# Attention and a gated scan in one launch: the transposes of the score maxima move ahead of a projection

## The chip, the cores and the metric

The kernel runs on one core of a Trainium2 chip. The metric is device time in microseconds for one execution, lower is better. Five engines work side by side, each through its own list of instructions, and they meet at semaphores: TensorE (PE in the profile), VectorE (DVE), ScalarE (ACT), GpSimd (POOL), and SyncE (SP), which here only issues DMAs. A waiting instruction holds up everything behind it on its engine.

## The reference

Two layers over x of 32 batches x 256 positions x 128 features, float32:

```
x = x + attention(layernorm(x))      # RMS norm, QKV, rotary position, 16 heads of 64,
                                     # 4 persistent keys, causal softmax, output projection
x = x + scan(layernorm(x))           # over the 32 batches in turn:
   f = sigmoid(xt @ wf.T + c @ uf.T + bf); i = sigmoid(...); g = tanh(...)
   c = f * c + i * g
   # then h = tanh(x @ wo.T + c_final @ uo.T + bo)
```

The softmax needs the largest score of each query. The kernel computes the scores twice: once in 16 bit with queries on the partitions, to find the maxima, and once in 32 bit with keys on the partitions, for the exponentials. The maxima must be transposed between the two, and that transpose is what the change moves.

## The kernel before

Everything runs in one software pipeline of 35 iterations j, one batch of 256 positions for each stage: in iteration j the kernel projects batch j, finds its maxima, attends with batch j - 1, divides and projects out batch j - 2, and runs the scan's gates for batch j - 3. Each iteration has eight slots s, one for each pair of heads. The order of every engine is written out by hand: a function `body(j, p)` for each engine, with a loop over s and one `if` after another. A call in one of these bodies is where the instruction stands on that engine, and the semaphores in the called function are all it waits for.

The steps that matter here, by their names:

- `project(j, p, s)` on TensorE (L1065, matmuls in L1078): six matmuls, which give queries and keys of pair s in one PSUM bank. It waits for `qk_read`, the rotation of the pair before.
- `rotate(j, s)` on VectorE (L832, two multiplications in L837 and L838). It waits for `qk_proj`, and for the exchange of two pairs earlier, whose buffer it takes.
- `swap(j, s)` on SP (L298, DMAs in L305): exchanges the odd and even rows of rope_b into rope_c. It waits for `qk_read` of its pair, and for GpSimd's sum of two pairs before.
- `rope_add` on GpSimd (L426, L430) sums both parts into qk; `hi` on ScalarE (L550, L555) makes the 16-bit copy qk_h.
- `scores_for_max(j, s)` on TensorE (L1104, L1117): scores of a pair in bank_sm; it stands three slots after the projection, so pairs 0 to 4 are done in slots 3 to 7 and pairs 5 to 7 in slots 0 to 2 of the next iteration. `maxima(j, s)` on VectorE (L840, L848) reduces them into `top`, four reductions, each followed by a read of the accumulator.
- `transpose_top(j, half)` on TensorE (L1121, L1125): two transposes of `top` for four pairs of heads, also into bank_sm. It waits for `max_done`, the maxima of the fourth pair. Half 0 is done in slot 7, half 1 in slot 3 of the next iteration.
- `copy_top(j, half)` on ScalarE (L579, L585): three copies from bank_sm to top_t. Before they are done, the next pair's `scores_for_max` may not overwrite the bank.
- `values` on TensorE (L1082, matmuls in L1097 and L1100) stands between the transposes and `scores_for_max` in slots 3 and 7.
- `scores_t` (L1129, L1142 to L1169) makes the second scores, ScalarE's exp (L570) the probabilities, `attend` (L1187) the product with the values, and `sums` (L1208) the row sums. VectorE's `invert` (L867, L871) takes their reciprocal in slot 1, SP stores it to DRAM (L312) and reads it back spread over partitions (L323, four DMAs between the exchanges of pair 2 and pair 3), and VectorE divides (L884) in slots 4 and 5.

Only the two halves' places change. Iteration 0 keeps TensorE's order in slot 7; in iteration 32 there is no projection any more.

Of the kernel before, what the change touches and what calls it, by code (L numbers as in the profile page):

```python
# [53 lines left out]
def build(nc, x, x_last, w_qkv_t, w_out_t, norm_w, pm_k, pm_v, ffn_w, ffn_b, bo_row, consts_f32, consts_cast,  # L54
# [9 lines left out]
    with ctx:  # L64
# [136 lines left out]
        def real(b):  # L201

            return not isinstance(b, int) or 0 <= b < NB
# [273 lines left out]
        def _(act):  # L477
# [16 lines left out]
            def load_batch(n):  # L494

                act.dma_start(x_sb[:, n, :].rearrange("p (q d) -> p q d", q=QT), x_d[:, n, :, :]).then_inc(ld_b[n % 4], 16)
# [169 lines left out]
            def body(j, p):  # L666
                a, b, c, d = real(j), real(j - 1), real(j - 2), real(j - 3)
                for s in range(NPAIR):
                    if s == 4 and real(j + 4):
                        load_batch(j + 4)  # L670
                    if s == 0 and d and j != NB + 1:
                        xt_high(j - 3)
                    if s == 1 and d and j - 3 == NB - 1:
                        gate_tanh_last(j - 3)
                    elif s in (1, 2) and d and j - 3 < NB - 1:
                        gate_tanh(j - 3, s - 1)
                    if s < 2 and j == 1:
                        end_values(s)
                    if s in (3, 4) and b:
                        value_copy(j - 1, s - 1)  # L680
                    if s == 3 and j == NB:
                        act.wait_ge(S["v_done"], 4 * (j - 1) + 3)
                        act.dma_start(v_sb[0:NPM, 0, DI // 2:DI], pm_v[:, DI // 2:DI]).then_inc(v_pm[1], 16)
                    if s == 5 and real(j + 1):
                        h_high(j + 1, 1 - p)
                    if s == 6 and a:
                        value_copy(j, 0)
                    if s == 7 and a:
                        value_copy(j, 1)
                    if s == 7 and c and j < NB:  # L690
                        second_norm(j - 2)
                    if b:
                        exp(j - 1, s)
                    if s == 0 and c:
                        raw_copy(j - 2, p, PV_AT[0])
                    if s == 0 and j == NB + 1:
                        second_norm(j - 3)
                        xt_high(j - 3)
                        pre_copy(FIN_SBUF[0])
                        pre_copy(FIN_SBUF[1])  # L700
                    if s == 3 and j == NB + 1:
                        pre_copy(FIN_SBUF[2])
                        pre_copy(FIN_SBUF[3])
                    if s in (2, 4, 5, 7) and b:
                        raw_copy(j - 1, 1 - p, PV_AT[s])
                    if s == 2 and b:
                        copy_top(j - 1, 1)
                    if s == 6 and a:
                        copy_top(j, 0)
                    if s == 0 and b:  # L710
                        hi(j - 1, NPAIR - 1)
                    if s >= 1 and a:
                        hi(j, s - 1)
                    if s == 1 and b:
                        end_keys(j - 1, 1)
                    if s == 6 and a:
                        end_keys(j, 0)
                    if s == 3 and real(j + 1):
                        first_norm(j + 1)
                    if s == 5 and d:  # L720
                        state_high(j - 3)
                    if j == 0 and s == 2:
                        end_high()
                    if j == 0 and s == 4:
                        mask_cast()
                    if isinstance(j, int) and j == 1 and s == 4:
                        late_casts()

            iterations(nc.scalar, body)

# [306 lines left out]
        def _(pe):  # L1038
# [292 lines left out]
            def body(j, p):  # L1331
                a, b, c, d = real(j), real(j - 1), real(j - 2), real(j - 3)
                for s in range(NPAIR):
                    if a:
                        project(j, p, s)
                    if s == 3 and b:
                        transpose_top(j - 1, 1)
                    if s == 7 and a:
                        transpose_top(j, 0)
                    if s == 0 and d and j - 3 == NB - 1:  # L1340
                        gates_last_c(j - 3)
                        transpose_xn(j, j - 3)
                        pe.wait_ge(S["pre_done"], len(FIN_SBUF))
                        out_x(FIN_PSUM[0])
                        gates_last_x(j - 3)
                        out_bias(xw_bank(FIN_PSUM[0]), False)
                        out_x(FIN_PSUM[1])
                        out_x(FIN_PSUM[2])
                        out_state(cf_bank).then_inc(S["cf_ready"], 1)
                        out_state(xw_bank(FIN_PSUM[0])).then_inc(S["fin_ready"], 1)  # L1350
                        out_cf(FIN_PSUM[1])
                        out_cf(FIN_PSUM[2])
                        for g in FIN_PSUM[3:]:
                            out_x(g)
                            out_cf(g)
                    elif s == 0 and d and j <= NB:
                        transpose_xn(j, j - 3)
                    if s in (1, 2) and d and j <= NB:
                        gates(j, j - 3, s - 1)
                    if s == 1 and j == NB + 1:  # L1360
                        pe.wait_ge(S["x1_done"], NB - 1)
                        out_x(FIN_SBUF[0])
                        pe.wait_ge(S["end_added"], NB)
                        out_x(FIN_SBUF[1])
                        transpose_xn(j, j - 3)
                        for i in range(4):
                            spread_last(i)
                        gates(j, j - 3, 0)
                    if s < 2 and j == 1:
                        end_values(s)  # L1370
                    if s in (3, 4) and b:
                        values(j - 1, 1 - p, s - 1)
                    if s == 5 and real(j + 1):
                        transpose_x(j + 1)
                    if s in (5, 6) and c and j != NB:
                        project_out(j - 2, p, 2 * (s - 5))
                        project_out(j - 2, p, 2 * (s - 5) + 1)
                    if s == 6 and j == NB + 1:
                        gates(j, j - 3, 1)
                        out_x(FIN_SBUF[2])  # L1380
                        out_x(FIN_SBUF[3])
                        out_bias(cf_bank, True)
                    if j == 0 and s == 2:
                        pe.wait_ge(S["end_xn"], 1)
                        T.transpose(ps_sum[:, 0:P], xn_end, ident_f[:, :]).then_inc(S["end_tr"], 1)
                    if j == 0 and s in (6, 7):
                        scores_for_max(j, s - 3)
                    if s == 6 and a:
                        values(j, p, 0)
                    if s == 7 and a:  # L1390
                        values(j, p, 1)
                    if s < 3 and b:
                        scores_for_max(j - 1, s + 5)
                    if s >= 3 and a and (j > 0 or s < 6):
                        scores_for_max(j, s - 3)
                    if b:
                        scores_t(j - 1, s)
                    if s == 0 and c:
                        attend(j - 2, NPAIR - 1, 0)
                    if s in (2, 4, 5, 7) and b:  # L1400
                        for i, pair in enumerate(PV_AT[s]):
                            attend(j - 1, pair, i * NT)
                    if s == 0 and c:
                        sums(j - 2, 2)
                        sums(j - 2, 3)
                    if s in (6, 7) and j == NB:
                        project_out(j - 2, p, 2 * (s - 6))
                        project_out(j - 2, p, 2 * (s - 6) + 1)
                    if s == 4 and b:
                        sums(j - 1, 0)  # L1410
                        sums(j - 1, 1)
                if isinstance(j, int) and j == 2:
                    pe.wait_ge(S["casts_dve"], 7)
# [91 lines left out]
```

## Time and profile before

| | |
|---|---|
| median of three executions | 1116.6 us (1115.69 to 1118.9) |
| the profiled execution | 1115.69 us |
| its span, first to last instruction | 1113.9 us |
| TensorE busy | 1065.7 us, 96% |
| VectorE busy | 939.5 us, 84% |
| ScalarE busy | 679.9 us, 61% |
| GpSimd busy | 636.1 us, 57% |
| mean granted TensorE clock | 0.988 |

The span is nearly the whole of the time, so the rows of the trace account for all that counts. Times in rows are microseconds from the span's start. Matmuls are pipelined: the duration shown for one is longer than the distance to the next, so the starts tell how TensorE moves on. An iteration of the steady state takes some 32 to 34 us.

### The profile page before, as it was taken

Reading aid. Unit: us, or ns where it says so; the run is one execution under the profiler, and the core shown is the slowest. Engines: PE = TensorE matmul, PEld = TensorE weight load, DVE = VectorE, ACT = ScalarE, POOL = GpSimd, SP = SyncE. Lnnn points to the kernel's source line nnn. Section 1 sums busy time; section 2 is a strip of 40 time slices with the busy share of each in tenths; the row PEclk is TensorE's granted clock in tenths of the full one; section 3 lists DMA queues with packets and bytes.
Section 4 is the critical chain, followed back from the end, with each engine's and each line's share of the span. In section 5 each row is a group of like instructions: output and inputs, shape, how many; then the busy total and the mean of one; then the engine's idle time right before and its main releaser. Section 6 shows DMA issues by size and latency. Waiting matters only on the chain.

```text
span 1113.9 us, 47136 instructions
## 1 busy us (share of the span) xinstructions
PE 1065.7 (96%) x18443; PEld 818.7 (74%) x18443; DVE 939.5 (84%) x3306; ACT 679.9 (61%) x1479; POOL 636.1 (57%) x819
## 2 busy tenths in 40 slices
PE   4989999999999999999999999999999999999986
PEld 2557777777777777787777777777777777777775
DVE  6787898888889889888989898888988879988645
ACT  4655665666666566666666666665666656666634
POOL 4556565657656556665656575565657656555510
PEclk8999999999999999999999999999999999999998
DMA  6222343442334343234444423444442333343205
GB/s 208 107 90 88 118 116 112 117 116 87 95 113 115 112 116 115 82 104 116 117 117 117 116 85 94 116 117 113 121 116 88 93 114 108 108 116 111 68 15 152
DMA packets 78030, 120.51 MB, mean 108 GB/s; under 512 B 13041, under 2 KB 35954, under 8 KB 77682
## 3 DMA queue, kind: packets, MB, share of 16 engines
q1 hardware_dynamic: 68714, 111.20, 33.5%
q10 hardware_dynamic: 9096, 6.30, 2.2%
q8 instruction: 147, 2.41, 0.9%
q14 instruction: 73, 0.60, 0.2%
HBM read 41.56 MB, written 8.78 MB: 45 GB/s over the span
## 4 chain that ended last, share of the span: by engine, by line
PE 51%; DVE 19%; DMA 16%; SPq 5%; issue 4%; POOL 3%; ACT 1%; DVEq 0%; POOLq 0%; ACTq 0%
DMA rope_c<-rope_b 14%; PE bank_pv L1187 10%; PE bank L1078 9%; PE bank_st L1142 6%; DVE masked L848 5%; PE bank_sum L1208 4%; PE bank_sm L1117 4%; PE bank_sum L1224 4%; PE bank L1100 3%; DVE linv L871 3%; DVE rope_a L837 3%; POOL qk L430 2%; PE bank L1326 2%; DVE raw L884 2%; PE bank L1328 2%
## 5 line engine op out<-in xcount | busy, mean ns | idle before, releaser
L430 POOL TENSOR_TENSOR qk<-rope_a,rope_c 128x512 f32<-128x512 f32 x256 | 340.6, 1331 | 298.3 <-DMA rope_c<-rope_b 279.7
L848 DVE CUSTOM_DVE_ANT_0 masked<-bank_sm,mask_q 128x132 bf16<-128x132 f32 (+1 forms) x1024 | 307.1, 354 | 23.4 <-PE bank_sm L1117 22.9
L423 POOL TENSOR_TENSOR prob<-prob 128x264 f32<-128x264 f32 x256 | 211.9, 828 | 107.3 <-ACT prob L570 105.6
L555 ACT ACTIVATE qk_h<-qk 128x512 f16<-128x512 f32 x256 | 161.4, 630 | 174.5 <-POOL qk L430 174.0
L837 DVE TENSOR_TENSOR rope_a<-bank,cos 128x512 f32<-128x512 f32 x256 | 174.0, 680 | 93.0 <-PE bank L1078 45.3
L570 ACT ACTIVATE prob<-bank_st 128x784 f32<-128x784 f32 x256 | 209.2, 817 | 53.0 <-PE bank_st L1151 52.2
L1187 PE MATMUL bank_pv<-prob,v_sb 128*64 128x256 f32 (+1 forms) x2048 | 203.5, 335 | 0.0
L1142 PE MATMUL bank_st<-qk 64*64 64x256 f32 (+3 forms) x4096 | 185.9, 298 | 0.8 <-ACT prob L570 0.6
L1142 PEld LDWEIGHTS bank_st<-qk 64*64 64x64 f32 x4096 | 167.2, 133 | 9.9 <-issue 1.9
L838 DVE TENSOR_TENSOR rope_b<-bank,sin 128x512 f32<-128x512 f32 x256 | 173.7, 679 | 0.0
L1187 PEld LDWEIGHTS bank_pv<-prob,v_sb 128*64 128x64 f32 x2048 | 126.8, 136 | 46.1
L1078 PE MATMUL bank<-h_hi,w_hi 128*128 128x256 f16 x512 | 144.1, 281 | 9.9 <-DVE rope_b L838 8.8
L1078 PE MATMUL bank<-h_hi,w_lo 128*128 128x256 f16 x512 | 141.9, 277 | 0.0
L1078 PE MATMUL bank<-h_lo,w_hi 128*128 128x256 f16 x512 | 141.6, 277 | 0.0
L1224 PE MATMUL bank_sum<-wo_sb,raw 128*128 128x128 f32 x992 | 122.4, 276 | 0.0
L1224 PEld LDWEIGHTS bank_sum<-wo_sb,raw 128*128 128x128 f32 x992 | 116.0, 192 | 1.9 <-DVE raw L884 1.2
L884 DVE SCALAR_TENSOR_TENSOR raw<-rinv,raw 128x512 f32<-128x512 f32 x124 | 97.1, 824 | 7.6 <-DMA rinv<-linv_scratch 7.4
L596 ACT ACTIVATE raw<-bank_pv 128x512 f32<-128x512 f32 (+1 forms) x160 | 81.5, 509 | 33.2 <-PE bank_pv L1187 30.3
L1117 PEld LDWEIGHTS bank_sm<-qk_h 64*64 64x64 f16 x2048 | 38.2, 105 | 86.0 <-issue 66.6
L1117 PE MATMUL bank_sm<-qk_h 64*64 64x68 f16 (+3 forms) x2048 | 86.5, 245 | 7.4 <-ACT qk_h L555 3.0
L848 DVE DVE_READ_ACCUMULATOR2_ANT top<- 128x1 bf16 x1024 | 85.3, 83 | 0.1
L1078 PEld LDWEIGHTS bank<-h_hi,w_hi 128*128 128x128 f16 x512 | 49.8, 97 | 47.4 <-issue 23.1
(241 smaller groups left out, 1762.5 us busy)
## 6 DMA issues: line engine op xcount, KB each, us to landing
rope_c<-rope_b SPq DMA_DIRECT2D x512, 128.0 KB, 2.1
rinv<-linv_scratch SPq DMA_DIRECT2D x124, 256.0 KB, 4.9
out<-x_sb SPq DMA_DIRECT2D x16, 256.0 KB, 3.7
linv_scratch<-linv SPq DMA_DIRECT2D x62, 64.0 KB, 2.1
x_sb<-x ACTq DMA_DIRECT2D x28, 128.0 KB, 5.9
xt<-w_qkv_t ACTq DMA_DIRECT2D x1, 1024.0 KB, 5.5
v_end<-v_end_scratch SPq DMA_DIRECT2D x64, 8.0 KB
v_sb<-pm_v SPq DMA_DIRECT2D x63, 8.0 KB
```

The source lines that it names most:

```text
L423: G.tensor_tensor(prob_2[:, SLOT[s], :, :], prob[:, SLOT[s], :, 0:NT - Q1], prob[:, SLOT[s], :, C0 + Q1:SCOL], ALU.add).then_inc(S["prob_a ...
L430: G.tensor_tensor(qk[:, s, :].rearrange("p (u n) -> p u n", u=2)[:, :, 0:NT], rope_a[:, (NPAIR * j + s) % 3, :].rearrange("p (u n) -> p u ...
L555: A.activation(qk_h[:, s, :].rearrange("p (u n) -> p u n", u=2)[:, :, 0:NT], qk[:, s, :].rearrange("p (u n) -> p u n", u=2)[:, :, 0:NT], A ...
L570: A.activation(prob[:, SLOT[s], :, :], ps_st[:, :, 0:SCOL], ACT.Exp).then_inc(S["exp_done"], 1)
L837: V.tensor_tensor(rope_a[:, (NPAIR * j + s) % 3, :], proj_bank(j, s)[:, :], cos[:, :], ALU.mult)
L838: V.tensor_tensor(rope_b[:, s % 2, :], proj_bank(j, s)[:, :], sin[:, :], ALU.mult).then_inc(S["qk_read"], 1)
L848: ins = V.tensor_tensor_reduce(masked[:, e, c0:c0 + n], ps_sm[:, e, c0:c0 + n], mask_q[:, c0:c0 + n], 1.0, LOWEST, ALU.add, ALU.max, top[: ...
L1078: last = T.matmul(proj_bank(j, s)[:, u * NT:(u + 1) * NT], W[q][:, col:col + P], H[p][:, par, NPM:NKEY], start=(i == 0), stop=(i == 2))
L1117: last = T.matmul(ps_sm[OWN[SIDE[qb]], e, c0:c0 + n], qk_h[OWN[e], s, qb * HB:qb * HB + HB], qk_h[OWN[e], s, NT:NT + n], start=True, stop= ...
L1142: T.matmul(ps_st[OWN[SIDE[kb]], e, st_cols(blk)], qk[OWN[e], s, NT + kb * HB:NT + kb * HB + HB], qk[OWN[e], s, q0:NT], start=(kc == 0), st ...
L1187: last = T.matmul(ps_pv[OWN[e], at + q0:at + NT], v_sb[:, kc, col:col + DH], prob[:, SLOT[s], e, c0:c0 + NT - q0], start=(kc == 0), stop=( ...
L1224: last = T.matmul(y_out(cj)[:, q * D:(q + 1) * D], raw[:, par, s, q * P:(q + 1) * P], wo_sb[:, s, :], start=(alone and s == 0 and q == 0), ...
```

## The change

On TensorE both transposes move ahead of the projection of their slot (half 0 only from iteration 1 on). On ScalarE the three copies move from the end of slots 2 and 6 to the beginning of slots 3 and 7, which puts them behind `hi` and, in slot 7, behind `end_keys`.

```
# ScalarE, body(j, p)
                 for s in range(NPAIR):
+                    if s == 3 and b:
+                        copy_top(j - 1, 1)
+                    if s == 7 and a:
+                        copy_top(j, 0)
                     if s == 4 and real(j + 4):
                         load_batch(j + 4)
...
-                    if s == 2 and b:
-                        copy_top(j - 1, 1)
-                    if s == 6 and a:
-                        copy_top(j, 0)
# TensorE, body(j, p)
                 for s in range(NPAIR):
+                    if s == 3 and b:
+                        transpose_top(j - 1, 1)
+                    if s == 7 and a and j > 0:
+                        transpose_top(j, 0)
                     if a:
                         project(j, p, s)
-                    if s == 3 and b:
-                        transpose_top(j - 1, 1)
-                    if s == 7 and a:
+                    if s == 7 and j == 0:
                         transpose_top(j, 0)
```

TensorE at the head of slot 7 (L1151 ends the second scores of slot 6, L1078 is the projection, L1125 the transposes, L1100 the values):

```order
 L1151 MATMUL bank_st<-mask_blk,ident_b 64x2x64 x4
-L1078 MATMUL bank<-h_hi,w_hi 128x256 [waits qk_read]
-L1078 MATMUL bank<-h_hi,w_lo 128x256
-L1078 MATMUL bank<-h_lo,w_hi 128x256
-L1078 MATMUL bank<-h_hi,w_hi 128x256
-L1078 MATMUL bank<-h_hi,w_lo 128x256
-L1078 MATMUL bank<-h_lo,w_hi 128x256
 L1125 MATMUL bank_sm<-ident_b,top 128x128 [waits max_done]
 L1125 MATMUL bank_sm<-ident_b,top 128x128
```

The six projection matmuls stand behind the two transposes now, word for word the same ones; in slot 3 they move in the same way. The wait for `max_done` therefore stands ahead of the projection.

ScalarE at the end of slot 2 (L570 is exp, L596 copies attention's output, L585 is `copy_top`, L555 is `hi` of pair 1, L606 copies values in slot 3):

```order
 L570 ACTIVATE prob<-bank_st 128x784
 L596 ACTIVATE raw<-bank_pv 128x512
-L585 ACTIVATE top_t<-bank_sm 128x128
-L585 ACTIVATE top_t<-bank_sm 128x64 x2
-L555 ACTIVATE qk_h<-qk 128x2x256
+L555 ACTIVATE qk_h<-qk 128x2x256
+L585 ACTIVATE top_t<-bank_sm 128x128
+L585 ACTIVATE top_t<-bank_sm 128x64 x2
 L606 ACTIVATE v_sb<-bank 128x512
```

The copies and `hi` change places. The orders of VectorE and SP are the same in both kernels.

## Rows read from the trace of the kernel before

**Rows 1.** The page's busy time by engine.
```profile
PE 1065.7 (96%) x18443; PEld 818.7 (74%) x18443; DVE 939.5 (84%) x3306; ACT 679.9 (61%) x1479; POOL 636.1 (57%) x819
```

**Rows 2.** Waits: engine, line, waited for; total, times, longest (us).
```profile
ACT top_t L585 <- PE bank_sm L1125: 30.6, 62, 4.5
PEld bank_sm L1125 <- DVE top L848: 24.0, 61, 0.9
```

**Rows 3.** Timeline around slot 7, j = 15: start, duration, engine, [idle before].
```profile
518.23 0.28 PE L1078 MATMUL bank<-h_hi,w_hi 128*128 128x256 f16 x1
...
519.18 0.08 DVE L848 DVE_READ_ACCUMULATOR2_ANT top<- 128x1 bf16 x1
...
519.31 0.29 PE L1125 MATMUL bank_sm<-ident_b,top 128*128 128x128 bf16 x2 [0.26 <-DVE top L848]
...
519.63 0.51 ACT L585 ACTIVATE top_t<-bank_sm 128x128 bf16<-128x128 f32 x3 [0.47 <-PE bank_sm L1125]
...
520.30 0.34 PE L1117 MATMUL bank_sm<-qk_h 64*64 64x68 f16 x8
...
520.48 0.68 DVE L837 TENSOR_TENSOR rope_a<-bank,cos 128x512 f32<-128x512 f32 x1
```

**Rows 4.** Timeline around slot 3 of j = 15, and rotation 5.
```profile
502.26 0.29 PE L1125 MATMUL bank_sm<-ident_b,top 128*128 128x128 bf16 x2
502.38 0.38 PE L1097 MATMUL bank<-w_hi,h_hi 128*128 128x512 f16 x1
...
503.23 0.34 PE L1117 MATMUL bank_sm<-qk_h 64*64 64x68 f16 x8
...
512.04 0.69 DVE L837 TENSOR_TENSOR rope_a<-bank,cos 128x512 f32<-128x512 f32 x1 [1.70 <-DMA rope_c<-rope_b]
```

**Rows 5.** Timeline, TensorE's transposes of j = 16, and of j = 27.
```profile
534.67 0.28 PE L1125 MATMUL bank_sm<-ident_b,top 128*128 128x128 bf16 x2
...
551.44 0.28 PE L1125 MATMUL bank_sm<-ident_b,top 128*128 128x128 bf16 x2
...
891.27 0.28 PE L1125 MATMUL bank_sm<-ident_b,top 128*128 128x128 bf16 x2
...
910.38 0.28 PE L1125 MATMUL bank_sm<-ident_b,top 128*128 128x128 bf16 x2 [0.59 <-DVE top L848]
```

**Rows 6.** Chain of waits from slot 1 to slot 5 of j = 15: start, duration, what.
```profile
498.27 1.68 DVE linv L871
...
505.89 6.03 DMA rope_c<-rope_b
```

**Rows 7.** TensorE's timeline: projection, values and scores without a wait between.
```profile
504.26 0.28 PE L1078 MATMUL bank<-h_hi,w_hi 128*128 128x256 f16 x1
...
505.01 0.41 PE L1100 MATMUL bank<-w_hi,h_hi 128*64 128x512 f16 x2
...
505.78 0.34 PE L1117 MATMUL bank_sm<-qk_h 64*64 64x68 f16 x8
...
514.01 0.28 PE L1078 MATMUL bank<-h_hi,w_hi 128*128 128x256 f16 x1
...
514.68 1.95 PE L1224 MATMUL bank_sum<-wo_sb,raw 128*128 128x128 f32 x16
516.46 0.38 PE L1097 MATMUL bank<-w_hi,h_hi 128*128 128x512 f16 x1
...
517.20 0.34 PE L1117 MATMUL bank_sm<-qk_h 64*64 64x68 f16 x8
```

**Rows 8.** Timeline of GpSimd and SP in slots 2 and 3.
```profile
500.94 1.27 POOL L430 TENSOR_TENSOR qk<-rope_a,rope_c 128x512 f32<-128x512 f32 x1
...
502.77 2.40 SPq L323 DMA_DIRECT2D rinv<-linv_scratch  x4
505.36 1.13 SPq L305 DMA_DIRECT2D rope_c<-rope_b  x2
```

**Rows 9.** A window: stretch, length, busy by engine, granted clock, DMA share, GB/s.
```profile
897.00:910.00 13.00, 11.42 (x175) 9.03 (x171) 8.54 (x28) 6.49 (x13) 6.10 (x5) 1.00 0.41 109
```

## The prediction

> **What bounds the kernel now.** I read the page first, then the waits, then the timeline of each engine through one iteration (j = 15, from 486 to 519 us, and the start of the next), then the chain of waits through it. TensorE is busy 96% of the span and VectorE 84% [rows 1], so two engines lie close together and neither figure alone says who waits. The waits do: the weight loads of TensorE's transposes of the maxima (L1125) wait 24.0 us for VectorE's masked maxima (L848), and ScalarE waits 30.6 us for those transposes [rows 2].
>
> Call T3 the transposes in slot 3, T7 those in slot 7. In [rows 3] VectorE's last accumulator read before T7 starts at 519.18 and lasts 0.08; T7 starts at 519.31, 0.05 us after its end. I read all 60 of iterations 2 to 31: the distance is 0.05 to 0.07 us in each. So the transposes always begin when VectorE is done, never when TensorE is free. What now fills the wait is the projection: six L1078 matmuls from 518.23 on [rows 3]. It is useful work in a gap.
>
> The second fact is the length of the two stretches. From T7 to T3 it is 15.36 us in nearly every iteration: 519.31 to 534.67 [rows 3, 5]. It is rigid, since TensorE works through from T7 to the scores of pair 6, and VectorE then runs without a pause through maxima, reciprocal, rotation and maxima to T3: the chain shows the reciprocal, linv, at 498.27 [rows 6]. From T3 to T7 it varies: 16.76 to 16.77 us in nine of 31 iterations (534.67 to 551.44 [rows 5]), where TensorE sets it: T3 to the scores of pair 3 is 14.94 us (502.26 to 517.20 [rows 4, 7]), the same in the fast iterations as here. It goes up to 19.11 us where the DMAs do (891.27 to 910.38 [rows 5]). There the chain goes linv, two stores by SP, the spread (four DMAs, issued from 502.77 for 2.40 us), the exchange for pair 3 at 505.36, its 6.03 us of flight, and the rotation at 512.04 [rows 6, 8].
>
> **What the change does, by parts.** It takes no instruction away and adds none. VectorE's and SP's orders stay as they are. TensorE gets the two transposes ahead of the six projection matmuls, ScalarE gets its three copies behind hi (and in slot 7 behind end_keys).
>
> Part 1, T7. T7 cannot start earlier, since it already starts 0.05 us after its input. So the projection's time comes out of the gap and onto the path behind T7. Before, the scores of pair 4 start at 520.30, 0.99 us after T7 [rows 3]; they wait for the copy (top_t starts 519.63, takes 0.51, and the scores come 0.16 later). After: transposes to the next matmul 0.12 (502.26 to 502.38 [rows 4]); projection to value matmuls of this kind 0.75 and from there to the scores 0.77 (504.26, 505.01, 505.78 [rows 7]); together 1.64. The copy is hidden then, and 0.66 is added. All of it lands on the rigid stretch, 31 times: 31 x 0.66 = 20.5 us. The bounds are 0.55 (0.65 of matmuls without the step to the values, less 0.10 of waiting for the copy) and 0.75 (the projection's whole slot, nothing saved), or 17 to 23 us.
>
> Part 2, T3. In the same way: 0.12, then 0.67 for the projection (514.01 to 514.68), then 0.74 for the values (516.46 to 517.20 [rows 7]), so 1.53 instead of 0.97 (502.26 to 503.23 [rows 4]): 0.55 later. But here it runs into the variable stretch. Where TensorE sets it, 16.76 becomes 17.31; where the DMAs set it above that, nothing is added. Seven of the 31 lie above 17.31 (17.60 to 19.11). The other 24 have a mean of 16.89, so 24 x 0.42 = 10.0 us. With 0.44 (0.65 less the 0.21 of waiting for the copy) it is 7.4, with 0.66 it is 12.8.
>
> Part 3, what the later projection does to VectorE. Rotation 3 now starts at T3 + 0.03 and lasts 1.3, both halves together. After the change it waits for the projection: 0.12, five steps of 0.11 and the last matmul's 0.28 [rows 3, 4], so it starts at about T3 + 0.95 and ends at T3 + 2.25. SP needs that for the exchange of pair 3, but it issues the spread until 505.17, T3 + 2.91 [rows 8]. The lateness of 0.93 fits under it with 0.65 to spare, and I cost it at nothing. VectorE then reaches rotation 5 some 0.65 later; it idled 1.70 there [rows 4]; in the iterations with the least, 0.6 us, TensorE sets the end anyway. Rotation 7 starts at T7 + 1.17 now (520.48 [rows 3]) and could start at T7 + 0.95: no delay.
>
> Part 4, ScalarE. In slot 3 hi of pair 1 needs GpSimd's sum, which ends 502.21, T3 - 0.05 [rows 8]. It starts at about T3 + 0.05, the copies at T3 + 0.57 and end at T3 + 1.08; the scores want them 0.15 earlier than T3 + 1.53. In slot 7 hi and end_keys fill time before T7, and the copies end near T7 + 1.0 against 1.49. Both are hidden under the projection. In the other direction nothing is gained: hi of pair 1 and of pair 5 are used one slot later, and no wait of TensorE on hi in steady state is near.
>
> **Sum.** 20.5 + 10.0 = 30.5 us. The profiled execution has a span of 1113.9 and took 1115.69, 1.8 more. 1113.9 + 1.8 + 30.5 = 1146.2; that execution is 0.9 below the median of 1116.6, so I say 1146. With both low bounds it is 1140, with both high ones 1152.
>
> **A rule weighed.** This trace's granted clock is 1.00, that is 2.4 GHz, from 897 to 910 us although TensorE was busy for only 11.42 of the 13.00 us, with a gap of 1.4 us in one piece [rows 9]. The Trainium skill, "TensorE: Matmul & The Clock Gate", Part 1, says that the array's clock is halved by idleness and returned by activity. The change makes two idle gaps in each iteration of about 0.8 us (in slow iterations up to 2.4) where now there are short ones. By the row these leave the clock alone, by the page's rule longer ones might not; I keep it as rival E.
>
> **Rivals.**
> A, the forecast: both projections leave their gaps, 1146, with 1138 to 1156 as its own range. 0.65.
> B, only T7 costs: the stretch from T3 has enough slack of its own to swallow Part 2, since exchange DMAs and not TensorE set T7 in more iterations than I think. For it: VectorE's 1.70 us of idleness in [rows 4]. Against it: the nine iterations at 16.76 to 16.77, all alike, where a path through a DMA would scatter. 1115.7 + 20.5 = 1136. 0.15.
> C, the exchange is hit: rotation 3's 0.93 us passes on to the exchange of pair 3 and by it to rotation 5 and T7. That decides if SP is free before T3 + 2.3; the rows have 2.91. Then 31 x 0.93 = 29 stands in place of 10: 1115.7 + 20.5 + 29 = 1165. 0.08.
> D, faster: the gap between T and the scores is the real bound. Once the copy hides under the projection, ScalarE no longer stands in front of hi (30.6 us of its waits are for the transposes [rows 2]), and if VectorE's maxima came early enough for T never to wait, 0.21 + 0.10 us go in each iteration: 31 x 0.31 = 9.6, 1106. 
> F, nothing moves by over 0.3%: the order of instructions does not matter, because TensorE gets back at T3 and T7 what it loses behind them. 1116. 0.04.
>
> **Range and chances.** 1132 to 1158 takes in A with its bounds, B, and the start of C's side. Within 0.3% (about 3.4 us, what a measurement of this kernel can tell from no change) I put 0.04, which is F. Faster gets D's 0.06, slower the 0.90 of A, B, C and E.
>
> **What would show it.** T7 to T3 should read 16.0 instead of 15.36, and no T3 to T7 should be below 17.3. T should still start 0.05 us behind VectorE's last accumulator read, with the L1078 matmuls behind it instead of ahead, and TensorE's wait on L848 should grow by some 40 us. The scores (L1117) should start 1.5 to 1.65 us after T, and the waits of rotation on the projection grow by nearly 1 us at slot 3. SP's exchange for pair 3 should still start right behind the spread. The forecast is wrong if T starts without waiting, if the exchange starts later than T3 + 3.1 for want of the rotation (C), or if TensorE's gap before T is filled by something I have not seen.

## The result, and the profile after

The changed kernel takes 1142.76 us (median of four executions, 1141.9 to 1144.12), the kernel before 1116.14 beside it (1114.99 to 1118.9). The ratio is 1.0234, with a 95% interval of 1.022 to 1.025: slower by 26.6 us. The forecast was 1146, within 1132 to 1158.

The page of the changed kernel, its busy times by engine, beside [rows 1]:

```profile
span 1144.9 us, 47136 instructions
PE 1057.4 (92%) x18443; PEld 821.1 (72%) x18443; DVE 932.2 (81%) x3306; ACT 686.0 (60%) x1479; POOL 632.0 (55%) x819
```

The same instructions, in number and nearly in time; the span grew by 31 us and no engine's busy time grew by more than 6.1 us, so most of it is waiting. The waits say whose (engine, line, waited for; total, times, longest):

```profile
DVE rope_a L837 <- PE bank L1078: 97.9, 96, 2.7
PEld bank_sm L1125 <- DVE top L848: 65.6, 62, 5.0
PE bank_sm L1125 <- DVE top L848: 53.4, 61, 4.8
ACT top_t L585 <- PE bank_sm L1125: 4.6, 6, 3.4
```

The same view of the kernel before has these two lines, for the rotation and for the maxima:

```profile
DVE rope_a L837 <- PE bank L1078: 45.3, 65, 2.7
DVE masked L848 <- PE bank_sm L1117: 22.9, 66, 2.1
```

The weight loads of the transposes waited 24.0 us for VectorE before [rows 2] and wait 65.6 now, 41.6 more. ScalarE's wait in front of its copies fell from 30.6 to 4.6 us, and bought nothing. VectorE waits 97.9 us for the projection where it waited 45.3; some 31 of the 52.6 us more are the rotation of slot 3, which waits some 1.04 us in each ordinary iteration and did not wait before.

Slot 7 of an ordinary iteration (j = 15), timeline of TensorE, VectorE and ScalarE (start, duration, engine, [idle before]):

```profile
534.23 0.09 DVE L848 DVE_READ_ACCUMULATOR2_ANT top<- 128x1 bf16 x1
...
534.38 0.28 PE L1125 MATMUL bank_sm<-ident_b,top 128*128 128x128 bf16 x2 [0.73 <-DVE top L848]
534.50 0.27 PE L1078 MATMUL bank<-h_hi,w_hi 128*128 128x256 f16 x1
...
535.25 0.41 PE L1100 MATMUL bank<-w_hi,h_hi 128*64 128x512 f16 x2
...
536.02 0.34 PE L1117 MATMUL bank_sm<-qk_h 64*64 64x68 f16 x8
...
535.04 0.49 ACT L585 ACTIVATE top_t<-bank_sm 128x128 bf16<-128x128 f32 x3
```

The transposes start 0.06 us behind the end of VectorE's last read (534.23 + 0.09); in [rows 3] it was 0.05. Call the transposes' start T3 in slot 3 and T7 in slot 7, as in the prediction. What changed is behind them: the scores for the maxima come at T7 + 1.64 where they came at T7 + 0.99. And slot 3 of the same iteration, with SP:

```profile
517.07 0.28 PE L1125 MATMUL bank_sm<-ident_b,top 128*128 128x128 bf16 x2 [0.77 <-DVE top L848]
...
518.58 0.34 PE L1117 MATMUL bank_sm<-qk_h 64*64 64x68 f16 x8
...
518.04 0.69 DVE L837 TENSOR_TENSOR rope_a<-bank,cos 128x512 f32<-128x512 f32 x1 [1.04 <-PE bank L1078]
...
517.57 2.40 SPq L323 DMA_DIRECT2D rinv<-linv_scratch  x4
520.16 1.13 SPq L305 DMA_DIRECT2D rope_c<-rope_b  x2
...
527.04 0.69 DVE L837 TENSOR_TENSOR rope_a<-bank,cos 128x512 f32<-128x512 f32 x1 [1.47 <-DMA rope_c<-rope_b]
```

T3 to the scores is 1.51 us instead of 0.97 [rows 4]. Rotation 3 starts at T3 + 0.97. SP still goes from the spread (until 517.57 + 2.40 = 519.97) straight to the exchange of pair 3, as in [rows 8], and VectorE still idles 1.47 us before rotation 5, where it idled 1.70 [rows 4]. T7 to T3 is now 550.39 - 534.38 = 16.01 us instead of 15.36. T3 to T7 is 534.38 - 517.07 = 17.31; the shortest before were 16.76, and this iteration had 519.31 - 502.26 = 17.05 [rows 3, 4]:

```profile
550.39 0.28 PE L1125 MATMUL bank_sm<-ident_b,top 128*128 128x128 bf16 x2 [0.76 <-DVE top L848]
```

Of the stretches from iterations 1 to 31, twenty-seven from T7 to T3 read 16.01 or 16.02 us, and twenty-two of those from T3 to T7 lie between 17.30 and 17.35.

### The profile page after: what moved, and what is told of

The parts are those of the page before. It is cut to its first block, busy times and chain, and to the rows that moved or that the text cites. A ratio compares the mean times of both kernels' runs of the same rounds, so it can differ in the third digit from the quotient of the medians.

```text
span 1144.9 us, 47136 instructions
## 1 busy us (share of the span) xinstructions
PE 1057.4 (92%) x18443; PEld 821.1 (72%) x18443; DVE 932.2 (81%) x3306; ACT 686.0 (60%) x1479; POOL 632.0 (55%) x819
## 4 chain that ended last, share of the span: by engine, by line
PE 51%; DVE 21%; DMA 13%; issue 6%; SPq 4%; POOL 2%; ACT 1%; DVEq 0%; POOLq 0%; ACTq 0%
DMA rope_c<-rope_b 11%; PE bank L1078 10%; PE bank_pv L1187 9%; DVE masked L848 7%; PE bank_st L1142 5%; PE bank_sum L1224 5%; PE bank_sum L1208 4%; PE bank_sm L1117 4%; DVE linv L871 4%; PE bank L1100 3%; DVE rope_b L838 3%; DVE rope_a L837 3%; SPq L323 2%; DMA linv_scratch<-linv 2%; PE bank L1097 2%
## 5 line engine op out<-in xcount | busy, mean ns | idle before, releaser
L423 POOL TENSOR_TENSOR prob<-prob 128x264 f32<-128x264 f32 x256 | 208.8, 816 | 147.8 <-ACT prob L570 147.3
L837 DVE TENSOR_TENSOR rope_a<-bank,cos 128x512 f32<-128x512 f32 x256 | 173.9, 679 | 132.8 <-PE bank L1078 97.9
L555 ACT ACTIVATE qk_h<-qk 128x512 f16<-128x512 f32 x256 | 160.1, 626 | 149.0 <-POOL qk L430 144.1
L570 ACT ACTIVATE prob<-bank_st 128x784 f32<-128x784 f32 x256 | 209.1, 817 | 61.8 <-PE bank_st L1151 60.5
L1078 PE MATMUL bank<-h_hi,w_hi 128*128 128x256 f16 x512 | 143.2, 280 | 2.6 <-DVE rope_b L838 1.5
L1078 PE MATMUL bank<-h_hi,w_lo 128*128 128x256 f16 x512 | 141.6, 276 | 0.0
L1078 PE MATMUL bank<-h_lo,w_hi 128*128 128x256 f16 x512 | 141.3, 276 | 0.0
L606 ACT ACTIVATE v_sb<-bank 128x512 f32<-128x512 f32 x128 | 75.8, 592 | 67.0 <-PE bank L1097 43.2
L596 ACT ACTIVATE raw<-bank_pv 128x512 f32<-128x512 f32 (+1 forms) x160 | 81.9, 512 | 43.2 <-PE bank_pv L1187 38.1
```

The costliest lines, as they stand in the source:

```text
L423: G.tensor_tensor(prob_2[:, SLOT[s], :, :], prob[:, SLOT[s], :, 0:NT - Q1], prob[:, SLOT[s], :, C0 + Q1:SCOL], ALU.add).then_inc(S["prob_a ...
L555: A.activation(qk_h[:, s, :].rearrange("p (u n) -> p u n", u=2)[:, :, 0:NT], qk[:, s, :].rearrange("p (u n) -> p u n", u=2)[:, :, 0:NT], A ...
L570: A.activation(prob[:, SLOT[s], :, :], ps_st[:, :, 0:SCOL], ACT.Exp).then_inc(S["exp_done"], 1)
L837: V.tensor_tensor(rope_a[:, (NPAIR * j + s) % 3, :], proj_bank(j, s)[:, :], cos[:, :], ALU.mult)
L1078: last = T.matmul(proj_bank(j, s)[:, u * NT:(u + 1) * NT], W[q][:, col:col + P], H[p][:, par, NPM:NKEY], start=(i == 0), stop=(i == 2))
```

## The experiments

Eleven runs follow, of nine new kernels; one kernel ran twice, and the changed kernel ran once more. They ran in three groups, each group beside the kernel before on its own chip. The median of before was 1120.5, 1118.0 and 1117.4 us there, with a spread of up to 10.5 us within a group, so the ratios count, and the lengths of the stretches in the traces more than these. Behind a ratio stands its 95% interval, and the microseconds are what the ratio makes of the time of before; a difference of medians can lie up to 1.4 us off it. "Floor" is the length that most stretches of a trace share and hardly any undercuts.

**Slot 7 alone.** TensorE's transposes ahead of the projection in slot 7, and the copies of slot 7 behind hi:

```
+                    if s == 7 and a and j > 0:
+                        transpose_top(j, 0)
                     if a:
                         project(j, p, s)
                     if s == 3 and b:
                         transpose_top(j - 1, 1)
-                    if s == 7 and a:
+                    if s == 7 and j == 0:
                         transpose_top(j, 0)
```

> Only slot 7 is changed, on TensorE and on ScalarE; slot 3 is as before. Theory A (the projection leaves a gap that VectorE makes, and its 0.65 us lands behind the transposes): T7 to T3 reads 16.0 us instead of 15.36, T3 to T7 keeps its floor of 16.76, 31 x 0.65 = 20 us, so 1136. Rival S (it is ScalarE's order that costs): about half the loss of the whole change, 13 us, 1129. Rival X (the exchange DMA behind slot 3's later rotation costs): nothing here, 1116.

Measured: 1138.56 us, 1.017 of before (1.0137 to 1.0204), or 19 us. T7 to T3 reads 16.01 us, T3 to T7 has its old floor of 16.76. It is the larger part, and it is as large as worked out.

**Slot 3 alone.** The mirror image of it:

```
+                    if s == 3 and b:
+                        transpose_top(j - 1, 1)
                     if a:
                         project(j, p, s)
-                    if s == 3 and b:
-                        transpose_top(j - 1, 1)
                     if s == 7 and a:
                         transpose_top(j, 0)
```

> Only slot 3 is changed, on TensorE and on ScalarE; slot 7 is as before. Theory A: T7 to T3 stays at 15.36 us, the floor of T3 to T7 goes from 16.76 to 17.31, and iterations above that keep their length: 8 to 10 us, 1124 to 1126. With the first experiment it adds up to the whole change. Rival X (rotation 3, some 0.93 us later, delays the exchange of pair 3 and rotation 5): T3 to T7 grows by 0.9 in the long iterations too, 25 us or more, 1141.

Measured: 1124.31 us, 1.0044 of before (1.0025 to 1.0064), or 5 us (3 to 7). T7 to T3 stays at 15.36 in the trace, and the floor of T3 to T7 is 17.31. Both lengths as expected, and rival X falls: the long stretches did not get longer by 0.9 us (seven of 17.46 to 19.18, against seven of 17.60 to 19.11 before). But the time is half of what the lengths of the profiled execution gave. 19 + 5 = 24 us is the whole change within the intervals.

**ScalarE's order alone.**

```
+                    if s == 7 and a:
+                        copy_top(j, 0)
+                    if s == 3 and b:
+                        copy_top(j - 1, 1)
                     if s == 4 and real(j + 4):
                         load_batch(j + 4)
...
-                    if s == 2 and b:
-                        copy_top(j - 1, 1)
-                    if s == 6 and a:
-                        copy_top(j, 0)
```

> Only ScalarE's order is that of the changed kernel (the copies of the maxima behind hi), TensorE's is that of before. Theory A: nothing hides the copies here. They start about 0.57 us behind T3 and 0.66 behind T7 instead of 0.32, so the scores come 0.20 to 0.25 later at T3 and 0.33 later at T7: 31 x 0.33 = 10 and some 3 for T3, 1129. Rival H (hi in front of the copies is worth something by itself): 1116 or below.

Measured: 1124.84 us, 1.0047 (1.0025 to 1.007), or 5 us where 13 were expected. Direction and mechanism hold, the size does not. In slot 7 at 525.68 (timeline of this kernel) the copies stand behind hi and end_keys, and TensorE waits for them:

```profile
525.68 0.28 PE L1125 MATMUL bank_sm<-ident_b,top 128*128 128x128 bf16 x2
...
526.34 0.50 ACT L585 ACTIVATE top_t<-bank_sm 128x128 bf16<-128x128 f32 x3
...
526.99 0.34 PE L1117 MATMUL bank_sm<-qk_h 64*64 64x68 f16 x8 [0.25 <-ACT top_t L585]
```

That is T7 + 1.31 instead of 0.99, the 0.33 that I had worked out. But it is the worst case: where the DMAs make T7 late, ScalarE is through with hi before T7 comes, and the copies start at T7 + 0.32 as ever. From iteration 2 to 30 T7 to T3 ranges over 15.35 to 15.68 in this trace, with one of 16.04. Together the stretches from iteration 2 on are 5.4 us longer than before where 10 were expected, while those from T3 give 2.9, the 3 that were expected.

**TensorE's order alone.** The transposes as in the changed kernel, the copies where they were.

> Only TensorE's order is that of the changed kernel; ScalarE makes the copies where it made them before. Theory A: the copies are hidden under the projection and the values in either order, so this is the time of the whole change, 1143 (1140 to 1146), with T7 to T3 at 16.0 and a floor of 17.31. Rival S (a part of the loss is the copies' place behind hi): 5 to 13 us faster than the whole change, 1130 to 1138. Rival H2 (ScalarE stuck in front of hi while T waits costs more than it did): slower than the whole change by over 5 us.

Measured: 1144.56 us, 1.0227 (1.0189 to 1.0266). That is the whole change. Its stretches have the same floors, 16.01 and 17.31, though its copies start at T + 0.32 again. So once the projection lies behind the transposes, ScalarE's part of the edit costs nothing and brings nothing that these floors or an interval of some 4 us to either side can show.

**Half of the projection ahead, half behind.** In slots 3 and 7 from iteration 1 on, `(0,)` being the first three matmuls and `(1,)` the other three. The cut stands against the changed kernel, whose copies it keeps:

```
+                    split = s in (3, 7) and a and j > 0
+                    if split:
+                        project(j, p, s, (0,))
...
                     if a:
-                        project(j, p, s)
+                        project(j, p, s, (1,) if split else (0, 1))
```

> The changed kernel with the projection cut in two: its first three matmuls ahead of the transposes, three behind them. Theory A: the loss is proportional to the work put behind the transposes. Scores at T7 + 1.31 and T3 + 1.19, so T7 to T3 15.68 us, floor of T3 to T7 16.98: 10 + 3 = 13 us over before. Rival Q (it is the wait standing at the head of the slot that costs, as TensorE's queue stands still, whatever is behind it): 0 to 5 us over before, since a third of a microsecond of work covers the wait's start.

Measured: 1130.13 us, 1.0118 (1.0085 to 1.015), or 13 us. Most stretches from T7 to T3 read 15.68 or 15.69, and the floor of T3 to T7 is 16.98. TensorE's timeline in slot 7:

```profile
523.33 0.27 PE L1079 MATMUL bank<-h_lo,w_hi 128*128 128x256 f16 x1
524.21 0.28 PE L1127 MATMUL bank_sm<-ident_b,top 128*128 128x128 bf16 x2 [0.61 <-DVE top L848]
524.33 0.27 PE L1079 MATMUL bank<-h_hi,w_hi 128*128 128x256 f16 x1
...
525.52 0.34 PE L1119 MATMUL bank_sm<-qk_h 64*64 64x68 f16 x8
```

T7 + 1.31. With nothing, half and all of the projection behind the transposes T7 to T3 is 15.36, 15.68 and 16.01 us: the loss grows in step with the work that was taken out of the gap. Rival Q, that a wait at the head of the slot costs by itself, expected 0 to 5 us here and falls.

**The change from iteration 3 on only.**

> The whole change, but only from iteration 3 on. Theory A without a cost of its own at the start: two of 31 iterations less, 2 us below the whole change. If the first iterations lose more than the steady state does (in the profile the transposes of iteration 2's slot 3 are 4.6 us late, where 1.5 was worked out), it is 4 to 6 us below it.

Measured: 1141.44 us (1138.43 to 1143.96), 1.0217 (1.0186 to 1.0248). It is 1.3 to 2.3 us below the two medians of the whole change, taken beside other executions of before, and the intervals overlap widely. Its own trace has T3 of iteration 2 at 77.57 us like before (77.74), where the changed kernel's has 82.38. The profiled execution thus shows a dear start, the medians do not confirm it.

**Filling both gaps.** The other way round: the values too go ahead of the transposes, and the second scores between them and the next scores for the maxima.

```
                     if a:
                         project(j, p, s)
-                    if s == 3 and b:
-                        transpose_top(j - 1, 1)
-                    if s == 7 and a:
+                    if s == 7 and j == 0:
                         transpose_top(j, 0)
...
                     if s == 7 and a:
                         values(j, p, 1)
+                    if s == 3 and b:
+                        transpose_top(j - 1, 1)
+                    if s == 7 and a and j > 0:
+                        transpose_top(j, 0)
...
+                    early = s in (3, 7) and a and b and j > 1
+                    if early:
+                        scores_t(j - 1, s)
                     if s >= 3 and a and (j > 0 or s < 6):
                         scores_for_max(j, s - 3)
-                    if b:
+                    if b and not early:
                         scores_t(j - 1, s)
```

> The other way round: from iteration 1 on, in slots 3 and 7, TensorE does the projection and the values ahead of the transposes (so VectorE's maxima are done by then), and from iteration 2 on the second scores of the slot between the transposes and the next scores for the maxima, which hides ScalarE's copies. Theory A (the order decides only through what fills the two gaps, the wait for VectorE and the wait for the copies): both gaps close, 0.4 to 0.7 us in each iteration, 12 to 20 us faster than before. Rival V (VectorE is then the bound, since it gets the scores of pairs 0 and 4 later by 0.4 to 0.7 us): no gain or slower than before, by 0 to 15 us.

Measured: 1117.45 us, 1.0008 (0.9986 to 1.003): no gain. Both gaps are closed (the transposes' weight loads wait 5.0 us for VectorE instead of 24.0), and yet the fastest iterations went from 32.12 to 32.04 us only. Rival V has the number right and the cause wrong: T3 starts some 0.53 us behind the end of VectorE's last read in most iterations and T7 0.16 to 0.79, and the chain that ended last is TensorE for 86% of the span by this kernel's page, where it was 51% before. TensorE is the bound, not VectorE. The 0.4 to 0.7 us I had expected were for the most part not idle time. TensorE's timeline in slot 7 of this kernel:

```profile
522.30 0.38 PE L1100 MATMUL bank<-w_lo,h_hi 128*64 128x512 f16 x2
522.51 0.38 PE L1100 MATMUL bank<-w_hi,h_lo 128*64 128x512 f16 x2
522.83 0.28 PE L1125 MATMUL bank_sm<-ident_b,top 128*128 128x128 bf16 x2
523.04 0.79 PE L1142 MATMUL bank_st<-qk 64*64 64x256 f32 x16
```

The first two rows hold a pair of values matmuls each. From pair to pair it takes 0.21 us, from the last pair to the transposes 0.32. From the transposes to the second scores it is 0.21, against 0.12 from the transposes to matmuls of their own shape [rows 4]. No wait stands in either, so some 0.1 us goes at each change of shape. That these steps are the whole of what I had counted as a gap is argued, not shown: no run takes one of them out.

**Filling in slot 7 alone, and in slot 3 alone.** The same edit with `s in (7,)` and with `s in (3,)`. The first ran twice.

> The same order as in the run before, in slot 7 only. Theory A: slot 7 has the larger part, where VectorE's rotation of pair 7 runs until 2.4 us after the transposes anyway and the scores come in time: 8 to 17 us faster than before. If slot 3's reordering hurts VectorE (its rotation 3 ends 1.3 us after the transposes and the maxima of pair 0 then wait for their scores), this one is faster than the two together.

> The fill in slot 7 once more, with more rounds: 0.3 to 0.5% faster than before if its first result (0.9965, 0.9946 to 0.9984) holds, by iterations in which the DMAs set T7, while the fastest iterations stay at 32.12 us.

Measured: 1113.81 us, 0.9965 (0.9946 to 0.9984), and again 1113.82 us, 0.9973 (0.9954 to 0.9993). That is 3 to 4 us faster than before, clear of the interval both times, and the only order that beats both kernels. Its fastest iterations still take 32.12 us: what it takes out is a part of the DMAs' lateness in the others, since T7 now stands 0.7 us later in TensorE's order and finds the maxima ready or nearly so: it starts 0.16 to 0.79 us behind VectorE's last read, where T3 still starts 0.05 to 0.07 behind it. That reading is argued from these distances and from the floors (T7 to T3 14.62, T3 to T7 17.50), not shown by a run of its own. The first run was expected to gain 8 to 17 us and gained 4; the second was expected at 0.3 to 0.5% and has 0.3.

> The fill (values ahead of the transposes, second scores between them and the next scores for the maxima) in slot 3 alone. Theory A: slot 3's wait is only some 0.1 us in most iterations, since TensorE's own work sets the floor, and rotation 3 meets later scores of pair 0: within 0.3% of before, no better than the fill in slot 7 alone. Rival: slot 3 helps as much as slot 7 did, 0.3 to 0.5% faster.

Measured: 1127.22 us, 1.008 (1.005 to 1.0111): slower, against both expectations. The waits of this kernel:

```profile
ACT top_t L585 <- PE bank_sm L1125: 48.2, 64, 4.5
...
DVE masked L848 <- PE bank_sm L1117: 40.0, 70, 2.1
```

VectorE waits 40.0 us for the scores of its maxima; before it was 22.9, and with slot 7 filled it is 23.4 and 24.0. In slot 3 the scores of pair 0 are on VectorE's path, in slot 7 those of pair 4 are not. But with both slots filled VectorE waits 41.5 us and nothing is lost, so this wait alone is not the cause. The trace shows where the time stands. T3 starts 0.53 us behind VectorE's last read now, and T7 to T3 is 15.84 us instead of 15.36 in nearly every iteration, 14.0 us in all from iteration 2 on. T3 to T7 gives back 3.4 of them, and there T7 still starts 0.05 to 0.06 us behind VectorE. With both slots filled T7 has up to 0.79 us of room behind VectorE's last read, in which lateness can vanish. That this is why the loss of 9 us is not seen there is argued, not shown, and why so little is given back with slot 3 alone stays open.

**The changed kernel once more.**

> The changed kernel once more, with more rounds, beside the kernel before on the same chip, because the sum said 30.5 us and the first medians differ by 26.6. If the missing 4 us are the long stretches from T3 to T7 (the executions of before have more of them than the profiled one, and what is above 17.31 us hides slot 3's cost), the difference of the medians stays at 24 to 28 us and the trace again has 16.01 and 17.31 as floors. If they were chance in the first four executions, it goes to 30 us or more.

Measured: 1143.72 us beside 1117.44, 1.023 (1.0204 to 1.0256): 26.3 us between the medians. The floors are 16.01 and 17.31 again. So the 4 us that are missing from the sum of 30.5 are no accident of the first four executions.

## Why the prediction was right, and where it was not

**What bounds the kernel.** Right. In all kernels with the old or the new order the transposes start 0.05 to 0.07 us behind VectorE in iterations 2 to 31, and what stands behind them decides.

**Part 1, T7.** Right: 1.64 us from T7 to the scores in the trace, as worked out, 16.01 for T7 to T3 against 16.0, 19 us alone (15 to 23) against 20.5.

**Part 2, T3.** The floor was right, 17.31. The sum over the iterations was mis-sized: 10.0 us forecast, 5 us (3 to 7) measured with slot 3 alone. The shortfalls against 17.31 were added up from one execution, and how many stretches lie above 17.31 changes from one to the next: the trace with slot 7 alone changed, whose T3 to T7 is untouched, has nine above it instead of seven and its shortfalls add up to 7.8 us. That covers about half of the difference. The profiled execution of before (1115.69 us) is also a quick one beside the medians of 1117.4 to 1120.5 us of the three groups, but which stretches the others lose their time in, no trace shows. Rival B was half true in its outcome: the DMA-set stretches do swallow a part of slot 3's cost, more of it than the one execution let expect.

**Part 3 and rival C.** Right at each place: the rotation at T3 + 0.97, the exchange straight behind the spread, 1.47 us of idleness left before rotation 5. Rival C falls with the experiment on slot 3 alone.

**Part 4.** Right: with the copies in their old place the kernel takes the same time. The copies of slot 7 end at 535.04 + 0.49, T7 + 1.15, where 1.0 was worked out, and are hidden all the same.

**The sum.** 30.5 us forecast, 26.6 and 26.3 measured. Between the two profiled executions the difference is 31.1 us (1146.75 against 1115.69), but not with the forecast's terms: from iteration 2 on the stretches from T7 give 19.3 us and those from T3 7.4, and some 4 us come from the first iterations, of which the forecast said nothing (T3 of iteration 1 is 1.5 us late, T3 of iteration 2 is 4.6 late where 0.7 follows from the terms). So it is in part luck that 30.5 lies so near to 31.1: the terms give 26.7 plus that 0.7, and the start, put at nothing, gives the rest.

**The start, and rival E.** The forecast put the start at nothing, and with 2.9 of these 4 us goes a lower granted clock. Rival E priced a slower clock in every iteration. In the steady state there is none: from T3 of iteration 3 to the last transposes of the changed kernel the granted clock is 1.00, that is 2.4 GHz, and so it is around the longest wait of j = 27, where TensorE was busy 3.65 of 5.00 us (stretch, length, busy by engine, granted clock; then the wait):

```profile
115.70:1083.52 967.82, 921.75 (x16453) 720.28 (x16453) 818.39 (x2944) 600.37 (x1302) 566.38 (x714) 1.00 0.36 105
932.00:937.00 5.00, 3.65 (x57) 2.72 (x56) 5.00 (x23) 3.63 (x8) 4.17 (x4) 1.00 0.24 85
...
936.74 0.29 PE L1125 MATMUL bank_sm<-ident_b,top 128*128 128x128 bf16 x2 [1.35 <-DVE top L848]
```

The Trainium skill, "TensorE: Matmul & The Clock Gate", Part 1, says that idleness halves the array's clock and activity returns it. Pauses of this length left it alone here. In iteration 1 it is otherwise. T7 waited 4.83 us there, with TensorE idle, where in the kernel before the pause in this slot was 3.70 us, in front of the projection. The two kernels' waits (before, changed) are:

```profile
61.01 0.40 PE L1078 MATMUL bank<-h_hi,w_hi 128*128 128x256 f16 x1 [3.70 <-DVE rope_b L838]
...
64.74 0.40 PE L1125 MATMUL bank_sm<-ident_b,top 128*128 128x128 bf16 x2 [4.83 <-DVE top L848]
```

From that T7 to the next T3 the windows read, for the kernel before, for the changed one, and for the two executions of the kernel with slot 7 filled, the second also for its first 6 us:

```profile
62.27:77.74 15.47, 14.16 (x270) 10.11 (x268) 12.07 (x47) 8.33 (x18) 9.37 (x13) 0.94 0.23 79
64.74:82.38 17.64, 15.51 (x268) 11.17 (x269) 12.11 (x47) 8.22 (x17) 9.37 (x13) 0.86 0.20 69
...
63.84:78.51 14.67, 12.68 (x264) 9.73 (x263) 10.77 (x45) 8.21 (x18) 9.34 (x13) 1.00 0.19 65
63.64:80.90 17.26, 15.26 (x265) 11.30 (x263) 10.79 (x45) 8.22 (x18) 9.34 (x13) 0.82 0.16 55
63.64:69.64 6.00, 5.31 (x58) 3.66 (x57) 1.22 (x8) 2.51 (x8) 3.21 (x3) 0.50 0.13 46
```

The kernel with slot 7 filled has one order of instructions, and TensorE stood idle for 3.7 us in this slot in both executions. Its stretch takes 14.67 us at a granted clock of 1.00 and 17.26 at 0.82, where the first 6 us have 0.50, that is 1.2 GHz. In the changed kernel the stretch takes 2.17 us more than before, of which 0.65 was worked out, so 1.5 are new. An earlier stretch, from T7 of iteration 0 to T3 of iteration 1, takes 13.30 us at 0.76 instead of 11.92 at 0.97, 1.4 more. So what the start costs changes with the clock, also between executions of one kernel; how much of it the edit itself brings about is not shown. The changed kernel's profiled executions lie above its medians, by 4.0 and 2.3 us, and the one of before does not; whether the others started at a better clock stays open. The price that rival E was given is also low by its own working: 31 us counts half a microsecond lost in each of 62 gaps, and a whole microsecond of work at half speed would lose one, or 62 us.

**Rivals D and F.** T never came free of its wait in the changed kernel, so D had no ground. Where it did come free, in both slots and in slot 7 alone, the gain was nothing and 3.5 us, not the 9.6 of D. F falls with the time itself, 2.3% above before.

## What to carry to other kernels

If an instruction always starts a fixed few hundredths after its producer, moving it earlier in its queue cannot make it earlier; it only takes the work that filled its wait and puts it behind it, and the price is that work's time, once for each place where the chain goes on from there. Look for a place where it can go later instead, into work that does not need it, and ask first whether the engine that would be relieved is waiting at all: the 0.1 us between two shapes of matmul is no wait that can be filled. When a sum runs over stretches of which some are set by DMAs, take it from several executions, since one profile fixes the mix by chance. And add up the first iterations by themselves, with their own granted clock: they are not a part of the steady state.

## What the runs showed of the hardware

A change of shape on TensorE took some 0.1 us here: 0.12 us from the 128-row transposes to 128-row matmuls, but 0.21 to the 64-row scores; 0.21 from one pair of 128*64 values to the next, but 0.32 to the transposes. With hardly a wait left at the transposes, the iteration still takes 32.04 us, 0.08 below the fastest of before: TensorE's own order of work was the floor.

The steady state repeats to 0.01 or 0.02 us from iteration to iteration and from chip to chip (15.36, 15.68, 16.01), at a granted clock of 1.00, while whole executions of the same kernel differ by some 10 us. The traces show two places for it: stretches that the DMAs set, and the first two iterations, in which the granted clock goes down to 0.50. Between the two profiled executions with slot 7 filled, the last transposes lie 4.2 us apart, and 2.4 of these stand already at T3 of iteration 2.
